# Four expert or tile numbers in one table word, and gate and up three pairs ahead, in a macaron mixture-of-experts block

## The chip, the cores and the metric

One Trainium2 chip, one NeuronCore, one launch. The metric is device time in microseconds (us); lower is better.

## The reference

The input is x, 1024 tokens of 256 features in f32. Three parts are added to it in turn: half of a mixture of experts (MoE), an RWKV-like attention and channel mix, and half of the same MoE again, each on a layer norm of x. Cut to what matters here, with `flat` the 1024 normed rows, 32 experts and 4 choices:

```python
scores = jnp.sqrt(jax.nn.softplus(flat @ router_w.T))
_, idx = jax.lax.top_k(scores + expert_bias, 4)
topv = jnp.take_along_axis(scores, idx, axis=1); topv /= topv.sum(-1, keepdims=True) + 1e-20
def body(acc, xs):                       # for each expert: wg, wu (128 x 256), wd (256 x 128)
    g = clip(flat @ wg.T, -7, 7); u = clip(flat @ wu.T, -7, 7)
    return acc + p[:, None] * (silu(g) * u @ wd.T)
out = scan over the experts + the same with a shared expert for every token
```

## The kernel before, in words

Each MoE (f = 0 and f = 1) runs only what was chosen. The 4096 choices are sorted by expert into 32 tiles of 128 slots. An expert's slots can begin or end inside a tile, so the work is a list of NPAIR = 63 pairs (tile, expert), and which pairs these are is known only on the chip. Two tables in on-chip memory hold them, one number for each pair: `e_tab` the expert, `t_tab` the tile. VectorE (DVE) makes them (L1084, L1085) from a count that TensorE (PE) makes out of `begun`, a 32 x 64 matrix of zeros and ones (L510). An engine that needs the numbers reads some of them into its registers with one instruction (`TENSOR_LOAD` in the order of instructions); an address is then made from a register.

For pair j the engines do:

- PE `turn_hid(j)` (L547): transposes the hidden rows of pair j into bank 4.
- PE `turn_x` (L522, for the first 32 pairs): transposes tile j + 4 of the gathered rows, in bank 0 or 1 by turns. GpSimd (POOL, L381) gathers the rows with indirect DMAs.
- PE `gate_up(j+2)` (L538): the products with the gate and up weights, two over the feature halves, in bank 2 or 3. The profile counts each f32 product as two matmuls, so this is four rows of 256 columns, and `down` is two.
- PE `down(j)` (L552): the product with the down weights, in bank 5 or 6.
- ScalarE (ACT): `copy_hid(j)` (L788) moves the transposed hidden rows out of bank 4, `keep_x` (L774) keeps the turned tile, `copy_x` (L784) copies the tile that the next `gate_up` needs, `silu(j+2)` (L792).
- DVE: `clip(j+2)` (L1111), `add_y(j)` (L1131), `gate(j+2)` (L1117, the product of silu and up).

Each engine runs its list in the order written, and semaphores tie the lists together: `down(j)` waits for `hidT_copied`, which `copy_hid(j)` sets; `turn_hid(j)` waits for `hid_ready`, which `gate(j)` sets. The pairs are written as 4 peeled pairs, a loop of 3 rounds of 8 pairs with `turn_x`, a loop of 4 rounds of 8 pairs without it, and 3 pairs at the end. At the head of the peeled pairs, of each round and of the end stands one table read: on PE 12 numbers (8 at the end, 4 ahead of the peeled pairs), on DVE 12, on ACT 8. Ahead of the pairs the first four tiles are turned and `gate_up(0)` and `gate_up(1)` run, with idle products (`warm`, L434) between. The shared expert's four down products (L569) stand at the end, one before the last `down`, three after it. When `add_y` of a pair is done, POOL scatters a finished tile to memory (L389); after the last scatter the rows are read back and summed into x.

## Time and profile before

| | |
|---|---|
| median of 3 runs | 461.22 us (460.94 to 461.69) |
| the profiled execution, its own time | 461.38 us |
| its span, first to last instruction | 459.6 us |
| mean granted clock of TensorE | 0.919 of full speed |
| busy: PE, PE weight loads, DVE, ACT, POOL | 383.4, 300.2, 303.2, 199.7, 185.8 us |
| the pairs of the first MoE, of the second | about 46 to 157 us, 325 to 435 us |

The engines' busy times are averages over stages with different limits. The profile counts only work on data as busy: table reads, register instructions and branches show as idle time of their engine, and where nothing else explains such idle time, its releaser reads "issue". PEld is the weight load that goes ahead of each matmul.

### The profile page before, as it was taken

To read this page: it belongs to the slowest core of one execution; us is meant where nothing else is said; L and a number is where in the kernel's file an instruction comes from. 1 tells how busy PE (TensorE), PEld (TensorE's weight loads), DVE (VectorE), ACT (ScalarE), POOL (GpSimd) and SP (SyncE) were. 2 spreads that over 40 slices of the span, in tenths; PEclk is the share of its full clock that TensorE was granted. 3 is DMA by queue.
4 is the path that set the end of the run, shared out by engine and by line. 5 is a ranking of instruction groups with operands and counts; after the bars stand their busy time and mean duration, and the time that the engine had idled before them with its cause. 6 is when DMAs were issued, how large, how long until landed. Compare 5 with 4: busy or idle time off the path is not lost.

```text
span 459.6 us, 7847 instructions
## 1 busy us (share of the span) xinstructions
PE 383.4 (83%) x2244; PEld 300.2 (65%) x2245; DVE 303.2 (66%) x825; ACT 199.7 (43%) x586; POOL 185.8 (40%) x202
## 2 busy tenths in 40 slices
PE   6995999999999708887999999867899999999900
PEld 6685787887877507353568657736688887777700
DVE  5489466677777659977116506588566767777737
ACT  1305366665545215446523433224366665455321
POOL 4027655523666527451002000125755531666625
PEclk9897699999999958989899999987699999999965
DMA  7973386550222272000000100010222210222284
GB/s 251 404 284 119 88 287 212 165 177 34 82 85 86 81 272 93 1 1 0 0 0 1 46 0 1 1 47 0 81 83 74 82 50 13 88 83 81 92 324 145
DMA packets 19418, 46.14 MB, mean 100 GB/s; under 512 B 3648, under 2 KB 7872, under 8 KB 19392
## 3 DMA queue, kind: packets, MB, share of 16 engines
q1 hardware_dynamic: 13248, 29.03, 18.0%
q0 software_dynamic: 6144, 16.79, 11.2%
q8 instruction: 13, 0.21, 0.2%
q14 instruction: 13, 0.11, 0.1%
HBM read 34.27 MB, written 11.53 MB: 100 GB/s over the span
## 4 chain that ended last, share of the span: by engine, by line
PE 66%; DVE 16%; DMA 5%; issue 5%; POOL 5%; ACT 2%; SPq 0%; DVEq 0%; POOLq 0%; ACTq 0%
PE bank L538 25%; PE bank L552 12%; PE bank L653 6%; PE bank L660 5%; DVE x_tok L1173 4%; PE bank L632 4%; PE bank L547 4%; PE bank L522 3%; DMA arena<-y_rows 3%; POOL arena L372 3%; PE bank L434 3%; DVE arena L996 2%; DMA arena<-n_rows,x_row 1%; DVE arena L1197 1%; PE bank L455 1%
## 5 line engine op out<-in xcount | busy, mean ns | idle before, releaser
L538 PE MATMUL bank<-w_gu,arena 128*128 x504 | 133.6, 389 | 0.2 <-ACT arena L784 0.2
L538 PEld LDWEIGHTS bank<-w_gu,arena 128*128 128x128 f32 x504 | 87.6, 194 | 11.7 <-ACT arena L784 1.0
L389 POOL DMA_INDIRECT y_rows<-arena,y_row x64 | 62.3, 973 | 62.5 <-DVE arena L1131 59.7
L381 POOL DMA_INDIRECT arena<-n_rows,x_row x64 | 62.1, 971 | 45.1 <-PE bank L522 38.5
L1111 DVE TENSOR_SCALAR arena<-bank 128x256 f32<-128x256 f32 x126 | 53.5, 425 | 38.8 <-PE bank L538 36.7
L1131 DVE SCALAR_TENSOR_TENSOR arena<-arena,again,bank 128x256 f32 x126 | 60.5, 480 | 25.4 <-PE bank L552 24.1
L552 PE MATMUL bank<-w_d,arena 128*128 x252 | 75.4, 381 | 0.7 <-ACT arena L788 0.7
L792 ACT ACTIVATE arena<-arena 128x128 f32<-128x128 f32 x126 | 39.0, 310 | 75.4 <-DVE arena L1111 75.2
L434 PE MATMUL bank<-upper,ones 128*128 128x128 bf16 x506 | 38.1, 246 | 20.0 <-DVE var_eps L1191 15.0
L362 POOL TENSOR_TENSOR rstd<-var_eps,neg_half 128x4 f32<-128x4 f32 (+1 forms) x11 | 11.6, 1060 | 104.1 <-DVE var_eps L964 92.2
L552 PEld LDWEIGHTS bank<-w_d,arena 128*128 128x128 f32 x252 | 47.5, 190 | 8.5 <-ACT arena L788 2.2
L784 ACT COPY arena<-arena 128x256 f32 x124 | 50.6, 408 | 0.0
L434 PEld LDWEIGHTS bank<-upper,ones 128*128 128x128 bf16 x506 | 36.3, 112 | 20.9 <-DVE var_eps L1191 15.4
L1117 DVE SCALAR_TENSOR_TENSOR arena<-arena,owned 128x128 f32<-128x128 f32 x126 | 43.7, 347 | 3.9 <-ACT arena L792 3.9
L547 PE MATMUL bank<-ident,arena 128*128 128x128 f32 x126 | 35.2, 279 | 9.2 <-issue 9.2
L788 ACT COPY arena<-bank 128x128 f32<-128x128 f32 x126 | 31.4, 250 | 12.8 <-PE bank L547 12.8
L1173 DVE SCALAR_TENSOR_TENSOR x_tok<-arena,prob,x_tok 128x256 f32<-128x256 f32 x48 | 26.1, 579 | 13.2 <-DMA arena<-y_rows 12.5
L547 PEld LDWEIGHTS bank<-ident,arena 128*128 128x128 f32 x126 | 17.7, 140 | 18.7 <-issue 14.3
L660 PE MATMUL bank<-w_val,arena 128*128 128x256 f32 x128 | 28.1, 379 | 0.0
L522 PE MATMUL bank<-ident,arena 128*128 128x128 f32 x128 | 26.3, 290 | 2.0 <-DMA arena<-n_rows,x_row 2.0
L774 ACT COPY arena<-bank 128x256 f32 (+1 forms) x64 | 23.9, 373 | 9.1 <-PE bank L522 9.1
L653 PE MATMUL bank<-arena,w_key 128*128 128x512 f32 x64 | 27.8, 592 | 0.0
(154 smaller groups left out, 481.9 us busy)
## 6 DMA issues: line engine op xcount, KB each, us to landing
w_gu<-in_wgu SPq DMA_DIRECT2D x16, 512.0 KB, 6.5
arena<-y_rows SPq DMA_DIRECT2D x16, 512.0 KB, 5.5
w_d<-in_wd SPq DMA_DIRECT2D x16, 256.0 KB, 7.4
n_rows<-n_tok SPq DMA_DIRECT2D x4, 512.0 KB, 5.9
w_sq<-in_wsq SPq DMA_DIRECT2D x5, 256.0 KB, 2.7
x_tok<-in_x SPq DMA_DIRECT2D x2, 512.0 KB, 4.1
arena<-n_rows,x_row POOLq DMA_INDIRECT x64, 2.8
w_key<-in_wkey SPq DMA_DIRECT2D x2, 512.0 KB, 3.7
```

The lines of the kernel that those rows point to most:

```text
L381: nc.gpsimd.indirect_dma_start(out=xs[:, s % XRING, :], out_offset=None, in_=n_dram, in_offset=bass.IndirectOffsetOnAxis(ap=x_row[:, s:s + ...
L389: nc.gpsimd.indirect_dma_start(out=y_dram, out_offset=bass.IndirectOffsetOnAxis(ap=y_row[:, s:s + 1], axis=0), in_=y_all[:, s, :], in_offs ...
L434: pe.matmul(bank[b][:, 0:P], ones[:], upper[:], start=True, stop=True)
L538: mm = pe.matmul(bank[2 + u][:, 0:2 * I], xsT[:, u, k, :], w_gu[:, bass.ds(e, 1), k, :], start=(k == 0), stop=(k == KD - 1))
L547: pe.transpose(bank[4][:, 0:P], hid[:, u, :], ident[:]).then_inc(hid_turned, 1)
L552: pe.matmul(bank[5 + u][:, 0:D], hidT[:, u, :], w_d[:, bass.ds(e, 1), :], start=True, stop=True) \
L653: mm = pe.matmul(bank[KEY_BANKS[n % 4]][:], w_key[:, k, b * P:(b + 1) * P], xc[:, 1, k, :], start=(k == 0), stop=(k == KD - 1))
L660: mm = pe.matmul(bank[b0 + t // 2][:, t % 2 * D:(t % 2 + 1) * D], kkT[:, c, t * P:(t + 1) * P], w_val[:, c, :], start=(c == 0), stop=(c == ...
L784: nc.scalar.copy(xsT[:, u:u + 1], xsT_all[:, bass.ds(t, 1)]).then_inc(xsT_copied, 1)
L1111: nc.vector.tensor_scalar(guc[:, u, :], bank[2 + u][:, 0:2 * I], -ALPHA, ALPHA, ALU.max, ALU.min).then_inc(clipped, 1)
L1131: nc.vector.scalar_tensor_tensor(out=y_t, in0=y_t, scalar=again[:, bass.ds(j, 1)], in1=bank[5 + u][:, 0:D], op0=ALU.mult, op1=ALU.add).the ...
L1173: ins = nc.vector.scalar_tensor_tensor(out=x_tok[:, t, :], in0=outputs, scalar=prob[:, t, k:k + 1], in1=x_tok[:, t, :], op0=ALU.mult, op1= ...
```

## The change

Four numbers of five bits are packed in one word, so each table has 16 words. Two ways of making and reading them change with that: the packed counts are made on PE by four small products of `begun` with powers of 32 (`field_one`), and each engine takes a number out of a word by a shift and a mask in its registers. On PE one word is read at the head of a group of pairs and the other words (two in a loop round) after the first `gate_up`; on ACT two words at the head; on DVE two words after the first `clip` and `gate`.

`gate_up` runs three pairs ahead (LEAD) in place of two: three stand ahead of the pairs, and none in the last three pairs. So `guc`, the clipped values, has four buffers, `down` goes round four banks (5, 6, 7, 1), `turn_x` keeps to bank 0 and waits until the tile before has been copied out, and `gate_up(j+3)` waits for `clip(j+1)`. DVE's order in a pair is now clip(j+3), gate(j+2), add_y(j). At the end the shared expert's products are spread between the last pairs' transposes and down products.

```diff
+FIELD, FIELDS = 5, 4
+WORDS = (NPAIR + 1) // FIELDS
+LEAD = 3
+Y_BANKS = (5, 6, 7, 1)
+SHARED_ORDER = (0, 2, 1, 3)
...
                 pe.matmul(bank[6][:, P:P + NPAIR + 1], ones_f[:], begun[:], start=True, stop=True)
+                begun_of = begun[:].rearrange("e (w n) -> e n w", n=FIELDS)
+                for n in range(FIELDS):
+                    pe.matmul(bank[6][0:1, 3 * P:3 * P + WORDS], field_one[:, n:n + 1], begun_of[:, n, :], start=(n == 0), stop=(n == FIELDS - 1))
...
-                def turn_x(s, r, loaded):
+                def turn_x(r, loaded, kept):
                     pe.wait_ge(xs_in[r], loaded)
+                    pe.wait_ge(xsT_kept, kept)
                     for k in range(KD):
-                        mm = pe.transpose(bank[s % 2][:, k * P:(k + 1) * P], xs[:, r, k * P:(k + 1) * P], ident[:])
+                        mm = pe.transpose(bank[0][:, k * P:(k + 1) * P], xs[:, r, k * P:(k + 1) * P], ident[:])
...
+                def number(words, n):
+                    return (words[n // FIELDS] >> (FIELD * (n % FIELDS))) & ((1 << FIELD) - 1)
...
-                def pairs(at, count, turn):
-                    e = experts_of(at, count + 4)
+                def pairs(at, word, count, turn):
+                    e = words_of(word, 1)
                     for v in range(count):
-                        turn_hid(at + v, v % 2)
+                        turn_hid(at + v, v)
                         if turn is not None:
-                            turn_x(v, v % XRING, turn + 16 * (v // XRING))
-                        gate_up(at + (v + 2), v % 2, e[4 + v])
-                        down(at + v, v % 2, e[2 + v])
+                            turn_x(v % XRING, turn + 16 * (v // XRING), at + (f * ST + v + 4))
+                        pe.wait_ge(clipped, at + (base + v + 2))
+                        gate_up(at + (v + LEAD), v + LEAD, number(e, v + LEAD))
+                        if v == 0:
+                            e = [e[0], *words_of(word + 1, count // FIELDS)]
+                        down(at + v, v, number(e, v))
...
-                for s in range(2):
-                    turn_x(s, s, nth(s))
-                for j in range(2):
-                    gate_up(j, j, e[2 + j])
-                    pe.wait_ge(xsT_kept, f * ST + j + 1)
-                    turn_x(2 + j, 2 + j, nth(2 + j))
-                    warm(8)
-                pairs(0, PEELED, nth(4))
+                for s in range(4):
+                    turn_x(s, nth(s), f * ST + s)
+                    if s == 3:
+                        pe.wait_ge(clipped, base + 1)
+                    if s != 1:
+                        gate_up(max(s - 1, 0), max(s - 1, 0), number(e, max(s - 1, 0)))
+                    warm(4)
+                pairs(0, 0, PEELED, nth(4))
...
-                e = experts_of(last - 2, 8)
-                turn_hid(last - 2, last % 2)
-                gate_up(last, last % 2, e[4])
-                down(last - 2, last % 2, e[2])
-                for j in range(last - 1, NPAIR):
-                    turn_hid(j, j % 2)
-                    if j < last:
-                        shared_down(f, 0)
-                    down(j, j % 2, e[j - last + 4])
-                for b in range(1, 4):
-                    shared_down(f, b)
+                rest = NPAIR - LEAD
+                e = words_of(rest // FIELDS, 1)
+                for n in range(LEAD):
+                    turn_hid(rest + n, rest + n)
+                    shared_down(f, SHARED_ORDER[n])
+                    down(rest + n, rest + n, number(e, n))
+                shared_down(f, SHARED_ORDER[LEAD])
...
-                        copy_x(at + (f * ST + v + 4) if keep else ST * (f + 1), (v + 1) % 2, t[v])
-                        silu(at + (v + 2), v % 2)
+                        copy_x(at + (f * ST + v + 5) if keep else ST * (f + 1), (v + 1 + LEAD) % 2, number(t, v))
+                        silu(at + (v + 2), (v + 2) % 4)
...
                     for v in range(count):
-                        clip(at + (v + 2), v % 2)
-                        add_y(at + v, v % 2, t[1 + v], first and v == 0)
-                        gate(at + (v + 2), v % 2)
+                        clip(at + (v + LEAD), (v + LEAD) % 4)
+                        gate(at + (v + 2), (v + 2) % 4)
+                        if v == 0:
+                            t = words_of(word, count // FIELDS)
+                        add_y(at + v, v % 4, number(t, v), first and v == 0)
```

How the change stands on PE, in three pieces. In them `TENSOR_LOAD` is a table read, `REGISTER_ALU` and `ISA` are register instructions (an ISA row can also be a wait), `bank<-ident,arena` is a transpose, `bank<-w_gu,arena` gate and up, `bank<-w_d,arena` down.

First, the head of the second loop on PE (the rounds without `turn_x`), before; the branch from the loop's end comes back to the table read:

```order
L594 UNCONDITIONAL_BRANCH
L594 ISA
L530 TENSOR_LOAD e_tab
L546 REGISTER_ALU
L547 MATMUL bank<-ident,arena 128x128 [waits hid_ready]
L536 ISA
L538 MATMUL bank<-w_gu,arena 128x256 [waits xsT_copied]
L538 ISA
L538 MATMUL bank<-w_gu,arena 128x256
L552 ISA
L552 MATMUL bank<-w_d,arena 128x256 [waits hidT_copied]
```

The same place on PE after the change, from the table read of one word to that of two:

```order
L543 TENSOR_LOAD e_tab
L563 ISA
L564 MATMUL bank<-ident,arena 128x128 [waits hid_ready]
L580 REGISTER_ALU
L553 ISA [waits clipped]
L555 REGISTER_ALU
L555 ISA
L555 MATMUL bank<-w_gu,arena 128x256 [waits xsT_copied]
L555 ISA
L555 MATMUL bank<-w_gu,arena 128x256
L543 ISA
L543 TENSOR_LOAD e_tab
```

The head keeps a table read, of one word; the second read has moved between the first gate and up products and the first down product, and register instructions have come in ahead of gate and up.

Second, a pair inside a round of the second loop on PE, before:

```order
L547 MATMUL bank<-ident,arena 128x128 [waits hid_ready]
L536 ISA
L538 MATMUL bank<-w_gu,arena 128x256 [waits xsT_copied]
L538 ISA
L538 MATMUL bank<-w_gu,arena 128x256
L552 ISA
L552 MATMUL bank<-w_d,arena 128x256 [waits hidT_copied]
```

And a pair of the same loop after the change:

```order
L564 MATMUL bank<-ident,arena 128x128 [waits hid_ready]
L553 ISA [waits clipped]
L555 REGISTER_ALU
L555 ISA
L555 MATMUL bank<-w_gu,arena 128x256 [waits xsT_copied]
L555 ISA
L555 MATMUL bank<-w_gu,arena 128x256
L569 REGISTER_ALU x2
L569 ISA
L569 MATMUL bank<-w_d,arena 128x256 [waits hidT_copied]
```

No product has come or gone; one wait and three register instructions have come into the pair (another pair of the round has four).

## Rows read from the trace of the kernel before

**Rows 1.** The page: chain that ended last by engine; PEld group of turn_hid.

```profile
PE 66%; DVE 16%; DMA 5%; issue 5%; POOL 5%; ACT 2%; SPq 0%; DVEq 0%; POOLq 0%; ACTq 0%
...
L547 PEld LDWEIGHTS bank<-ident,arena 128*128 128x128 f32 x126 | 17.7, 140 | 18.7 <-issue 14.3
```

**Rows 2.** PE timeline, turn_hid of chosen pairs: start us, us, engine, line [idle before].

```profile
59.39 0.27 PE L547 MATMUL bank<-ident,arena 128*128 128x128 f32 x1
61.49 0.33 PE L547 MATMUL bank<-ident,arena 128*128 128x128 f32 x1 [0.31 <-issue]
63.25 0.27 PE L547 MATMUL bank<-ident,arena 128*128 128x128 f32 x1
...
86.86 0.27 PE L547 MATMUL bank<-ident,arena 128*128 128x128 f32 x1
...
90.92 0.27 PE L547 MATMUL bank<-ident,arena 128*128 128x128 f32 x1
...
100.67 0.27 PE L547 MATMUL bank<-ident,arena 128*128 128x128 f32 x1
...
106.02 0.27 PE L547 MATMUL bank<-ident,arena 128*128 128x128 f32 x1
...
113.06 0.27 PE L547 MATMUL bank<-ident,arena 128*128 128x128 f32 x1
...
117.06 0.27 PE L547 MATMUL bank<-ident,arena 128*128 128x128 f32 x1
...
150.24 0.27 PE L547 MATMUL bank<-ident,arena 128*128 128x128 f32 x1
...
152.04 0.30 PE L547 MATMUL bank<-ident,arena 128*128 128x128 f32 x1 [0.24 <-issue]
...
153.56 0.27 PE L547 MATMUL bank<-ident,arena 128*128 128x128 f32 x1
```

**Rows 3.** Timeline of PE's weight loads at two heads of rounds.

```profile
89.19 0.14 PEld L547 LDWEIGHTS bank<-ident,arena 128*128 128x128 f32 x1 [0.95 <-issue]
...
115.53 0.14 PEld L547 LDWEIGHTS bank<-ident,arena 128*128 128x128 f32 x1 [1.30 <-issue]
```

**Rows 4.** PEld's waits, pairs of the first and second MoE: total, times, longest.

```profile
PEld bank L547 <- issue: 7.2, 7, 1.3
...
PEld bank L547 <- issue: 7.1, 7, 1.3
```

**Rows 5.** Timeline of the pair ahead of the head at 115.53 us.

```profile
113.17 1.03 PE L538 MATMUL bank<-w_gu,arena 128*128 x4
...
113.50 0.25 ACT L788 COPY arena<-bank 128x128 f32<-128x128 f32 x1
...
114.03 0.59 PE L552 MATMUL bank<-w_d,arena 128*128 x2
```

**Rows 6.** Timeline, second MoE: the last table write and PE's first load behind it.

```profile
323.13 0.29 DVE L1085 SCALAR_TENSOR_TENSOR t_tab<-cb,pair_no 1x64 int32<-1x64 f32 x1
...
323.83 1.63 PEld L434 LDWEIGHTS bank<-upper,ones 128*128 128x128 bf16 x16 [0.63 <-issue]
```

**Rows 7.** Timeline, start of the second MoE.

```profile
326.19 0.37 ACT L810 COPY arena<-bank 128x256 f32<-128x256 f32 x1 [2.80 <-PE bank L522]
...
327.25 0.69 PE L522 MATMUL bank<-ident,arena 128*128 128x128 f32 x2 [1.10 <-DMA arena<-n_rows,x_row]
...
327.73 1.92 PE L538 MATMUL bank<-w_gu,arena 128*128 x4
...
334.35 0.27 PE L547 MATMUL bank<-ident,arena 128*128 128x128 f32 x1
```

**Rows 8.** Window table, same start: PE, PEld, DVE, ACT, POOL busy, PE clock, DMA.

```profile
325.00:329.00 4.00, 2.90 (x14) 2.25 (x13) 2.33 (x9) 1.02 (x3) 3.09 (x4) 0.50 0.30 86
```

**Rows 9.** PE timeline: the last down product of the first MoE.

```profile
155.60 0.70 PE L552 MATMUL bank<-w_d,arena 128*128 x2 [0.35 <-ACT arena L788]
```

**Rows 10.** Timeline: a small f32 product on PE; DVE's copy of the counts.

```profile
30.60 0.24 PE L488 MATMUL bank<-cnt_rep,upper_e 32*32 32x32 f32 x2
...
322.64 0.22 DVE L1081 COPY cb<-bank 128x64 f32<-128x64 f32 x1
```

More of the change, by code:

```diff
@@ L770, in mixture, with keep_x, words_of, number @@
                     nc.scalar.activation(sh_g[:, half, :], sh_g[:, half, :], ACT.Silu).then_inc(sh_silu, 1)
-                def keep_x(s, u):
+                def keep_x(s):
                     act.wait_ge(xs_turned, s + (f * ST + 1))
-                    nc.scalar.copy(xsT_all[:, bass.ds(s, 1)], bank[u][:, 0:D].rearrange("p (a k c) -> p a k c", a=1, k=KD)).then_inc(xsT_kept, 1)
-                def tiles_of(at, count):
+                    nc.scalar.copy(xsT_all[:, bass.ds(s, 1)], bank[0][:, 0:D].rearrange("p (a k c) -> p a k c", a=1, k=KD)).then_inc(xsT_kept, 1)
+                def words_of(word, count):
                     return nc.values_load_multi_w_load_instructions(
-                        t_tab[0:1, bass.ds(at, count)], engines=(mybir.EngineType.Activation,), min_val=0, max_val=ST - 1,
-                        skip_runtime_bounds_check_because="a tile's number is a count of at most ST - 1 boundaries")[1]
+                        t_tab[0:1, bass.ds(word, count)], engines=(mybir.EngineType.Activation,), min_val=0, max_val=(1 << FIELD * FIELDS + 1) - 1,
+                        skip_runtime_bounds_check_because="four fields of five bits and a carry")[1]
+                def number(words, n):
+                    return (words[n // FIELDS] >> (FIELD * (n % FIELDS))) & ((1 << FIELD) - 1)
                 def copy_x(kept, u, t):
@@ L791, in silu, with pairs @@
                     act.wait_ge(clipped, j + (base + 1))
[L792 to L796 removed]
+                    nc.scalar.activation(sg[:, u % 2, :], guc[:, u, 0:I], ACT.Silu).then_inc(silu_done, 1)
+                def pairs(at, word, count, keep):
+                    t = words_of(word + 1, count // FIELDS)
                     for v in range(count):
@@ L1116, in gate, with words_of, number @@
                     dve.wait_ge(silu_done, j + (base + 1))
-                    nc.vector.scalar_tensor_tensor(out=hid[:, u, :], in0=sg[:, u, :], scalar=owned[:, bass.ds(j, 1)], in1=guc[:, u, I:2 * I],
+                    nc.vector.scalar_tensor_tensor(out=hid[:, u % 2, :], in0=sg[:, u % 2, :], scalar=owned[:, bass.ds(j, 1)], in1=guc[:, u, I:2 * I],
                                                    op0=ALU.mult, op1=ALU.mult).then_inc(hid_ready, 1)
-                def tiles_of(at, count):
+                def words_of(word, count):
                     return nc.values_load_multi_w_load_instructions(
-                        t_tab[0:1, bass.ds(at, count)], engines=(mybir.EngineType.DVE,), min_val=0, max_val=ST - 1,
-                        skip_runtime_bounds_check_because="a tile's number is a count of at most ST - 1 boundaries")[1]
+                        t_tab[0:1, bass.ds(word, count)], engines=(mybir.EngineType.DVE,), min_val=0, max_val=(1 << FIELD * FIELDS + 1) - 1,
+                        skip_runtime_bounds_check_because="four fields of five bits and a carry")[1]
+                def number(words, n):
+                    return (words[n // FIELDS] >> (FIELD * (n % FIELDS))) & ((1 << FIELD) - 1)
                 def add_y(j, u, t, first=False):
@@ L1130, in add_y @@
                     dve.wait_ge(y_done, j + (base + 1))
-                    nc.vector.scalar_tensor_tensor(out=y_t, in0=y_t, scalar=again[:, bass.ds(j, 1)], in1=bank[5 + u][:, 0:D],
+                    nc.vector.scalar_tensor_tensor(out=y_t, in0=y_t, scalar=again[:, bass.ds(j, 1)], in1=bank[Y_BANKS[u]][:, 0:D],
                                                    op0=ALU.mult, op1=ALU.add).then_inc(y_added, 1)
-                for j in range(2):
-                    clip(j, j)
-                    gate(j, j)
@@ L1150, in mixture @@
-                t = tiles_of(last - 2, 4)
-                clip(last, last % 2)
-                add_y(last - 2, last % 2, t[1])
-                gate(last, last % 2)
-                add_y(last - 1, (last - 1) % 2, t[2])
-                add_y(last, last % 2, t[3])
-                for b in range(4):
-                    dve.wait_ge(sh_y_done, 4 * f + b + 1)
+                clip(0, 0)
+                clip(1, 1)
+                gate(0, 0)
+                clip(2, 2)
+                gate(1, 1)
@@ L1159, in mixture @@
+                rest = NPAIR - LEAD
+                t = words_of(rest // FIELDS, 1)
+                gate(NPAIR - 1, (NPAIR - 1) % 4)
+                for n in range(LEAD):
+                    add_y(rest + n, (rest + n) % 4, number(t, n))
+                for n, b in enumerate(SHARED_ORDER):
+                    dve.wait_ge(sh_y_done, 4 * f + n + 1)
                     xv = x_tok[:, 2 * b:2 * b + 2, :].rearrange("p t d -> p (t d)")
```

93 lines of the change are left out of this document (47 added, 46 removed).

## The prediction

> **What bounds the kernel now.** I read the chain that ended last first: 66% of the span is PE's [rows 1], and two long stretches of it are the pairs of the two MoEs. So the next view was the order of time on PE there, by one product that comes once a pair, `turn_hid`. Inside a round its starts lie evenly: 1.625 us apart with `turn_x` (90.92 to 100.67 is six pairs), 1.408 us without (106.02 to 113.06 is five) [rows 2]. A pair without `turn_x` is filled by its products: 0.11 for `turn_hid` (113.06 to 113.17), 0.86 for gate and up (to 114.03), and the rest, 0.44, down [rows 2, 5]. The table of waits has no idle time of PE inside rounds [rows 4]; there PE sets the pace, and DVE and ACT follow.
>
> At the heads of the rounds the even step breaks, and the releaser is "issue": PE waits for no data that the profile shows. Each loss is the time over the head less the ordinary steps [rows 2]:
>
> - into the first loop: 59.39 to 63.25 is 3.86, less 2 x 1.625: 0.61
> - rounds 2 and 3 of it (shown 86.86 to 90.92): 4.06 less 3.25: 0.81 each
> - into the second loop: 100.67 to 106.02 is 5.35, less 1.625 and 2 x 1.408: 0.91
> - its other three rounds (shown 113.06 to 117.06): 4.00 less 2.82: 1.18 each
> - the end: 150.24 to 153.56 is 3.32, less 2.82: 0.50
>
> That is 0.61 + 1.62 + 0.91 + 3.54 + 0.50 = 7.2 us for an MoE. The wait table has the same 7 waits in both MoEs, 7.2 and 7.1 us, and the page 14.3 in all [rows 1, 4]. So about 14 us is there to be had, if all of the stall goes.
>
> **What the stall is made of.** Before each head the last thing PE's list waits for is `hidT_copied`, for `down`. In the pair ahead of the head at 115.53 that copy ends at 113.75, 0.69 after its `turn_hid` [rows 2, 5]; PE's next weight load starts at 115.53 [rows 3], 1.78 later. If the list goes on from the copy, then the down product, the branch, the read of 12 numbers and the first register instructions take 1.78, while PE has work left for 114.47 - 113.75 = 0.72. The same sum elsewhere, always from `turn_hid` + 0.69 [rows 2]: into the first loop, 12 numbers and no branch back, 60.08 to 61.49 is 1.41; at the end, 8 numbers, 150.93 to 152.04 is 1.11. And at the start of the second MoE 4 numbers are read and the first load starts 0.41 after the table was written (323.42 to 323.83) [rows 6]. So the time falls with the count: 0.30 for the four numbers from 12 to 8, 0.70 for the next four with the down product in it: 0.075 to 0.175 a number. I take 0.08, near the cleaner pair; the branch back is then 1.78 - 1.41 = 0.37.
>
> TensorE's queue is 64 deep and other instructions can be queued while the sequencer works on a control instruction (the Trainium skill, Advanced Engine Details and Errata, Engine Queue Depths and Sequencer Loop). By that rule the read would lie under queued products and cost nothing; the idle rows at the heads do not agree, unless the stall is something other than the read, and that is a rival below.
>
> **The change, part by part.**
>
> The head of a round reads 1 word in place of 12 numbers: 11 x 0.08 = 0.88 less. Losses of 0.81, 0.91 and 0.61 would be gone and 1.18 would fall to 0.30. I leave 0.15 for each round of the first loop and 0.2 into the second, since more register instructions now stand between the read and gate and up; 0.1 into the first loop; 0.3 three times; 0.1 at the end (7 numbers fewer, 0.56 against 0.50). Left: 0.1 + 0.3 + 0.2 + 0.9 + 0.1 = 1.6. Gain 7.2 - 1.6 = 5.6 an MoE. Bounds: nothing left is 7.2; with 0.05 a number (under the clean pair) some 3.9.
>
> The second read, two words behind gate and up, is covered by the 0.86 of that product [rows 5]; its price is at most the 0.41 that four numbers and a semaphore took [rows 6]. Without the cover it would cost up to 0.41 in each of 8 groups, 3.3 an MoE.
>
> Register instructions: three or four more in each of 63 pairs on PE. The trace has no row for one; I bound it by zero and by the 0.08 of a number. 3 x 0.08 = 0.24, covered by the 0.72 of products that PE still has when the copy arrives. Taken at nothing; uncovered it is 15 us an MoE.
>
> The new waits: `gate_up(j+3)` for `clip(j+1)`, which follows a product that lies a whole pair back; `turn_x` for a copy that ACT makes in the pair before; both hidden by that pair (1.4 to 1.6). Were `turn_x` late, the transpose, gate and up and down behind it on PE would be late. ACT's `copy_x` now waits for the `keep_x` just ahead of it, not for the one of a pair ago: some 0.1 to 0.2, in an engine that holds 2% of the chain [rows 1]. DVE's list has the same three operations; `gate` comes a pair earlier than needed, and `add_y` only POOL waits for.
>
> The start. Before, `gate_up(0)` at 327.73 stood behind the second tile's gather (PE idle 1.10), though its own tile was copied at 326.56 [rows 7]. Now it starts at once, 1.1 earlier, but one gate and up more runs ahead of the pairs: 0.86 at the full clock, 1.7 at half, and the granted clock there is 0.50 [rows 8]. That is -0.25 to +0.6 until `turn_hid(1)` (334.35 now), and each tile's turn now waits for the copy of the one before out of a single bank, a few tenths not all under idle products. I take +0.5 an MoE.
>
> The end. The last down product starts 3.56 after the third last `turn_hid` (152.04 to 155.60, with 0.35 of waiting) [rows 2, 9]; now two full steps, a transpose and a shared product as large as gate and up: 2.82 + 0.97 = 3.79. The shared products left behind it lie beside the scatter. +0.2 an MoE.
>
> The table. Four products like that of 0.24 [rows 10], 0.96 at most; DVE comes to the counts without waiting [rows 10], and one word in place of four numbers gives 0.24 back. Between -0.2 and +0.7; I take +0.1.
>
> Sum: 2 x (-5.6 + 0.5 + 0.2 + 0.1) = -9.6. The profiled execution took 461.38, so 451.8; the median of the runs is 0.16 below it: **451.6 us**.
>
> **The rivals.**
>
> - *All of the stall goes* (the read is dearer per number, up to 0.175, and the start costs nothing because its products close up): 461.2 - 14.4 = 447. The 0.70 from 8 to 4 numbers speaks for it, the branch's 0.37 against. 16%.
> - *Register work sets PE's pace.* Three more instructions and a wait in each pair, with 0.72 of cover. Each 0.01 us beyond the cover is 1.26 us over 126 pairs; at 0.05 it ends at 458, and from 0.076 the gain is gone and it is slower. For it: PE's issue is what stalls now, and the second pair after a head is still a little long. Against: no idle time inside rounds. 10%.
> - *A read costs the same whatever it reads.* Then each head stalls as before, and the second read adds what 0.86 doesn't cover: its fixed price would be near 1.1 and it stands ahead of `down`, some 0.4 in 16 groups: 461.2 + 6.4 + 1.6 = 469, slower. It decides as soon as one word costs over about 0.9. Against it stand the 0.41 and the 1.11 [rows 2, 6]. 4%.
> - *The change doesn't do what it says:* the stall is the break in the list itself, the branch and the first instructions behind it, and not the read. Then nothing goes, and start, end and table cost 1.6: 462.8. A compare-and-branch takes about 108 ns (the Trainium skill, Advanced Engine Details and Errata, Control Flow Timing); by an estimate from that the branch would be a tenth of the 1.18. Against it in rows: into the first loop there is no branch back, and 0.61 is lost all the same. 4%.
>
> **How the numbers follow.** The forecast has 66%, its own range 448.5 to 455. No change that can be measured is within 0.2%, 0.9 us. Slower: the last two rivals and 3 of the register rival's 10, 11%; faster 86%; between, 3%. The range goes from 446.5 (all of the stall) to 457.5 (register work at 0.05).
>
> **What would show it.** Idle time "issue" of `turn_hid`'s weight loads falls from 14.3 to about 3; two steps over a head without `turn_x` take 3.1, not 4.0. The steps inside rounds stay 1.625 and 1.408: longer ones would show register work or the single bank. No new idle time ahead of down products; that would be the second read. `turn_hid(1)` of the second MoE comes some 0.5 later behind its first `turn_x`. It would be wrong if heads kept 0.8 to 1.2.

## The result: 2.3 us faster, a quarter of the forecast

The changed kernel takes 459.08 us (median of 20 runs, 457.62 to 461.88), the kernel before 461.37 (20 runs) beside it: a ratio of 0.995, 95% interval 0.9936 to 0.9964. Forecast were 451.6, with 446.5 to 457.5 as range. The direction held; the size did not, by 7.5 us. The profiled execution took 460.36.

The page of the changed kernel, against [rows 1]: the chain by engine, then groups of instructions, with the idle time before them at the end of the row.

```profile
PE 69%; DVE 17%; DMA 5%; POOL 3%; issue 3%; ACT 3%; SPq 0%; DVEq 0%; ACTq 0%
...
L555 PEld LDWEIGHTS bank<-w_gu,arena 128*128 128x128 f32 x504 | 86.8, 192 | 17.6 <-issue 3.2
...
L1161 DVE SCALAR_TENSOR_TENSOR arena<-arena,again,bank 128x256 f32 x126 | 60.6, 481 | 21.8 <-issue 9.3
...
L569 PEld LDWEIGHTS bank<-w_d,arena 128*128 128x128 f32 x252 | 46.6, 190 | 11.0 <-issue 5.1
```

The waits of PE's weight loads in the pairs of the first MoE (total, times, longest), against [rows 4]:

```profile
PEld bank L569 <- issue: 2.4, 7, 0.4
PEld bank L564 <- issue: 2.1, 6, 0.4
PEld bank L555 <- issue: 1.6, 6, 0.3
```

Before there was one stall at a head, ahead of `turn_hid`, 7.2 us an MoE. That one has shrunk to 2.1 us; over both MoEs it is 4.6, where about 3 was forecast. But two have come in beside it: ahead of gate and up (L555) and ahead of `down` (L569). The three together are 6.1. The starts of `turn_hid` over two heads say the same, against [rows 2]:

```profile
72.93 0.27 PE L564 MATMUL bank<-ident,arena 128*128 128x128 f32 x1
74.66 0.32 PE L564 MATMUL bank<-ident,arena 128*128 128x128 f32 x1
76.96 0.27 PE L564 MATMUL bank<-ident,arena 128*128 128x128 f32 x1
...
112.49 0.27 PE L564 MATMUL bank<-ident,arena 128*128 128x128 f32 x1
...
116.16 0.27 PE L564 MATMUL bank<-ident,arena 128*128 128x128 f32 x1
...
123.19 0.27 PE L564 MATMUL bank<-ident,arena 128*128 128x128 f32 x1
124.60 0.27 PE L564 MATMUL bank<-ident,arena 128*128 128x128 f32 x1
126.18 0.32 PE L564 MATMUL bank<-ident,arena 128*128 128x128 f32 x1
128.23 0.27 PE L564 MATMUL bank<-ident,arena 128*128 128x128 f32 x1
```

With `turn_x` a head loses 76.96 - 72.93 - 3.25 = 0.78 (0.81 before); without, 116.16 - 112.49 - 2.82 = 0.85 or 128.23 - 124.60 - 2.82 = 0.81 (1.18 before). Summed over every head the first MoE loses 5.0 and the second 5.5 us, 10.5 in all. Before it was 14.4 by the prediction's sum (13.9 with each head read by itself), and 3.2 were forecast to be left; the 7.3 between 10.5 and 3.2 are nearly the whole miss. Inside rounds the steps are the old ones (116.16 to 123.19: five of 1.406).

**The row that the prediction missed.** It says of the register work that "the trace has no row for one", and it works a read's price out from gaps. The view of a single source line lists the sequencer's own instructions too, as engine PEldq. Of the kernel before, the line that reads the table and the branch of the second loop (duration in ns, least, median, most; first and last start):

```profile
L530 PEldq TENSOR_LOAD <-e_tab x20: 337/854/1049, 44.3 to 429.1; - x20
...
L594 PEldq COMPARE_BRANCH  x8: 76/208/209, 113.9 to 429.0; - x8
```

And of the changed kernel: the same line for all reads, then that line and those between `turn_hid` and `down` at the head at 126 us.

```profile
L543 PEldq TENSOR_LOAD <-e_tab x36: 303/312/672, 44.3 to 428.0; - x36
...
L543 PEldq TENSOR_LOAD <-e_tab x1: 305/305/305, 125.7 to 125.7; - x1
...
L580 PEldq ALU_OP  x1: 36/36/36, 126.2 to 126.2; - x1
L553 PEldq FUSED_REGOPS  x1: 61/61/61, 126.3 to 126.3; - x1
L555 PEldq ALU_OP  x1: 36/36/36, 126.4 to 126.4; - x1
L555 PEldq FUSED_REGOPS  x2: 46/46/46, 126.5 to 126.7; - x2
L543 PEldq TENSOR_LOAD <-e_tab x1: 547/547/547, 126.9 to 126.9; - x1
L569 PEldq ALU_OP  x1: 32/32/32, 127.5 to 127.5; - x1
L569 PEldq FUSED_REGOPS  x1: 46/46/46, 127.6 to 127.6; - x1
```

The engine's side of that head, with ACT's copy that the `down` ahead of it waited for:

```profile
124.91 0.27 ACT L808 COPY arena<-bank 128x128 f32<-128x128 f32 x1 [0.56 <-PE bank L564]
...
126.17 0.14 PEld L564 LDWEIGHTS bank<-ident,arena 128*128 128x128 f32 x1 [0.41 <-issue]
...
126.62 0.73 PEld L555 LDWEIGHTS bank<-w_gu,arena 128*128 128x128 f32 x4 [0.30 <-issue]
...
127.69 0.30 PEld L569 LDWEIGHTS bank<-w_d,arena 128*128 128x128 f32 x2 [0.35 <-issue]
```

Laid side by side these account for most of the head. The copy ends at 125.18. The list goes on through the branch; a read of one word takes 0.305 from 125.7, and `turn_hid`'s load starts at 126.17. Four register instructions (126.2 to 126.5; 36, 61, 36 and 46 ns, 0.18 together) stand in the 0.30 before gate and up's load, 126.62, and a fifth at 126.7 between its two halves; the other 0.12 has no row. Then the second read: two words take 0.547 from 126.9 to 127.45, two more register instructions follow, and `down`'s load starts at 127.69, though the load before it ended at 127.35. So 12 plain numbers took 0.85 to 1.05, but one word takes 0.31 and two take 0.55: 0.85 in all, as much as before. The kernel is faster all the same, since part of the second read lies under gate and up: of its 0.55 and two register instructions, 0.35 shows as idle time.

### The profile page after: what moved, and what is told of

The parts are those of the page before. It is cut to its first block, busy times and chain, and to the rows that moved or that the text cites. A ratio compares the mean times of both kernels' runs of the same rounds, so it can differ in the third digit from the quotient of the medians.

```text
span 458.6 us, 8797 instructions
## 1 busy us (share of the span) xinstructions
PE 388.3 (85%) x2260; PEld 299.5 (65%) x2261; DVE 305.1 (67%) x825; ACT 213.2 (46%) x588; POOL 185.7 (41%) x205
## 4 chain that ended last, share of the span: by engine, by line
PE 69%; DVE 17%; DMA 5%; POOL 3%; issue 3%; ACT 3%; SPq 0%; DVEq 0%; ACTq 0%
PE bank L555 25%; PE bank L569 13%; PE bank L669 6%; PE bank L676 5%; DVE x_tok L1204 4%; PE bank L648 4%; PE bank L564 3%; PE bank L535 3%; DMA arena<-y_rows 3%; POOL arena L381 3%; PE bank L443 2%; DVE arena L1021 2%; DVE bn L976 2%; DVE arena L1228 1%; PE bank L464 1%
## 5 line engine op out<-in xcount | busy, mean ns | idle before, releaser
L555 PE MATMUL bank<-w_gu,arena 128*128 x504 | 133.7, 388 | 2.1 <-ACT arena L830 0.9
L555 PEld LDWEIGHTS bank<-w_gu,arena 128*128 128x128 f32 x504 | 86.8, 192 | 17.6 <-issue 3.2
L569 PE MATMUL bank<-w_d,arena 128*128 x252 | 76.4, 385 | 0.1
L808 ACT COPY arena<-bank 128x128 f32<-128x128 f32 x126 | 33.4, 265 | 56.4 <-PE bank L564 54.1
L569 PEld LDWEIGHTS bank<-w_d,arena 128*128 128x128 f32 x252 | 46.6, 190 | 11.0 <-issue 5.1
L676 PEld LDWEIGHTS bank<-w_val,arena 128*128 128x128 f32 x128 | 24.2, 190 | 3.7 <-issue 0.5
```

Source lines behind the costliest of these rows:

```text
L555: mm = pe.matmul(bank[2 + u % 2][:, 0:2 * I], xsT[:, u % 2, k, :], w_gu[:, bass.ds(e, 1), k, :], start=(k == 0), stop=(k == KD - 1))
L569: pe.matmul(bank[Y_BANKS[u % 4]][:, 0:D], hidT[:, u % 2, :], w_d[:, bass.ds(e, 1), :], start=True, stop=True) \
L676: mm = pe.matmul(bank[b0 + t // 2][:, t % 2 * D:(t % 2 + 1) * D], kkT[:, c, t * P:(t + 1) * P], w_val[:, c, :], start=(c == 0), stop=(c == ...
```

## The experiments

Times are medians beside runs of the kernel before on the same chip; across chips only ratios are compared (0.001 is 0.46 us).

**Is it the second read, the list three ahead, or the order of the loop?** `one_read` takes the three words in one read; `packed_lead2` is the kernel before with packed numbers on TensorE and nothing else new; `lead3_plain` the changed kernel with plain numbers; `rotated` turns TensorE's loops round, so that a read lies ahead of `down`, and writes the last round of each loop out straight.

```
# one_read
-                    e = words_of(word, 1)
+                    e = words_of(word, 1 + count // FIELDS)
...
-                        if v == 0:
-                            e = [e[0], *words_of(word + 1, count // FIELDS)]
# packed_lead2 (before)
-                    e = experts_of(at, count + 4)
+                    e = experts_of(word, 1 + count // FIELDS)
# lead3_plain
-                e_tab[:], counts, ...
+                e_tab[:, 2:NPAIR + 3], cb[0:1, :], ...
-                    e = words_of(word, 1)
+                    e = words_of(at, count + LEAD)      # reads e_tab[at + 2 ...]
# rotated
+                    e = words_of(word, 1 + count // FIELDS)
+                    for v in range(count):
+                        down(at + v, v, number(e, v))
+                        ahead(at + (v + 1), ...)        # turn_hid, turn_x, gate_up three ahead
```

> The changed kernel, but PE reads the three words of a group in one read at its head, none behind gate and up. Theory A (right behind a head PE's list has no lead, so branch, both reads and the register instructions lie one after the other; a read costs some 0.3 and 0.08 for each word): idle time ahead of the down product, 0.35 to 0.41, goes, that of the hidden transpose grows by 0.15 to 0.2; the loss at a head without tile transposes falls from 0.85 to 0.65, time 459.1 - 3 = 456. Rival B (a read costs the same whatever it reads): the loss falls by a whole read, to 0.45, time 453.5. Rival C (the register instructions hold the down product up, not the read): the loss stays 0.85, time 459.

Measured: 463.8 us, ratio 1.0023 (1.0004 to 1.0042). Slower than the changed kernel, which no theory gave. Reading two of the words apart, partly under gate and up, is worth 0.7% by the ratios.

> The kernel before with packed expert words on PE alone, three words in one read at each head, gate and up two pairs ahead as before. Theory A: 9 numbers fewer in a read, less 0.7, two or three register instructions more, plus 0.2: the loss at a head without tile transposes falls from 1.18 to 0.7, time 461.4 - 6 = 455. Rival E (the lead is what gained): no better than before, 461 to 462. Rival B (a read costs the same whatever it reads): 461 to 463.

Measured: 463.7, 1.004 (1.0019 to 1.0061). Missed by 9 us: packing alone loses.

> The changed kernel with plain expert numbers on PE, 11 in one read at each head (tile numbers stay packed on ACT and DVE). Theory A: the read costs 10 x 0.08 more at the head, the second read and the shift and mask go; idle time of the hidden transpose at a head back to 1.2 to 1.3, none ahead of the down product, loss 1.1, time 461 to 462. Rival E (the third pair ahead is what gained the 2 us): 458 to 459.

Measured: 507.07, 1.0977 (1.0938 to 1.1017). Missed by 45 us, and the most telling of the four: eleven numbers, one fewer than before, read at 2.64 us.

> The changed kernel with PE's loops turned round: a round begins with the read of three words and the down product, and ends with gate and up of the pair that comes next, so branch and read stand where PE's list is ahead by one gate and up product (the last round of each loop is written out). Theory A: branch and read then lie under about a microsecond of products; the loss at heads falls from 0.57 to 0.85 to about 0.1, time 459.1 - 8 = 451. Rival D (the break in the list itself stalls PE, wherever it stands): losses stay above 0.5, time 457 to 459.

Measured: 457.82, 0.991 (0.9877 to 0.9943). Near D's number, and only in part by D's mechanism: the stall moved ahead of `down`; by `turn_hid`'s starts in the first MoE the heads behind a branch back still lose 0.5 to 1.0, the two that were written out straight 0.38 and 0.28.

**What sets a read's price: how many numbers, the count, or the start?** Reads of the kernel before with other counts (`count + 12`, `count + 5` in place of `count + 4`), and with the table written and read one place further on. `rotated_plain` is `rotated` with 12 plain numbers from multiples of four.

```
# before_20, before_13
-                    e = experts_of(at, count + 4)
+                    e = experts_of(at, count + 12)      # count + 5
# before_shift
-                nc.vector.tensor_scalar(e_tab[:, 2:NPAIR + 3], ...
+                nc.vector.tensor_scalar(e_tab[:, 3:NPAIR + 4], ...
-                        e_tab[0:1, bass.ds(at, count)]
+                        e_tab[0:1, bass.ds(at + 1, count)]
# rotated_plain (rotated)
-                    e = words_of(word, 1 + count // FIELDS)
+                    e = words_of(at, count + 4)         # plain numbers, pair j at place j
```

> The kernel before, with 20 numbers read at each round's head in place of 12; the eight more are not used. Start and count stay multiples of four. Theory P (the prediction's: a read costs 0.08 for each number): 8 x 0.08 = 0.64 more at 14 heads, 9 in all, 470. Theory G (numbers from a start and in a count that are multiples of four are read in fours, and only those that are not go one at a time at about 0.3): a four costs at most what the three fours of before cost at a head, 1.0 / 3 = 0.33, so two more cost 0.2 to 0.66 at a head, 464 to 470, and if a four is nearer to 0.1 than to 0.3 then 464. Theory L (a read has one fixed price of about 1, whatever it reads): 461 to 462.

Measured: 468.16, 1.0134 (1.0114 to 1.0155). Theory L falls; P's 470 and G's 464 to 470 are not told apart.

> The kernel before, with 13 numbers read at each round's head in place of 12, from the same starts; the one more is not used. Theory P (0.08 a number): 14 x 0.08 = 1.1, 462.5. Theory L (fixed price): 461 to 462. Theory C (a count that is no multiple of four is read one at a time, at about 0.3): 13 x 0.3 = 3.9 where 12 cost about 1.0, so 2.9 more at 14 heads, 41 in all, 502. Theory S (what counts is the start): no change, 461 to 462. A fourth way, fours first and then the one left over: 0.3 more at 14 heads, 466.

Measured: 463.63, 1.0042 (1.0021 to 1.0063). Theory C falls. The fourth way, fours and then the one left over, gave 466, too much; its mechanism is the one that the reads bear out below (a median of 1.11 for thirteen numbers, 0.85 for twelve).

> The kernel before, with the table of experts written one place further on and read from one place further on: the same 12 numbers, but the read starts at no multiple of four. Theory P, theory L and theory C (the count alone): no change, 461 to 462. Theory S (a start that is no multiple of four makes the read go one number at a time): 12 x 0.3 = 3.6 in place of 1.0 at 14 heads, 36 in all, 498.

Measured: 511.11, 1.1046 (1.1015 to 1.1077): the same twelve numbers, one place further on, cost 49 us. The start counts; theory S gave 498, 13 too few.

> The turned-round kernel (down, then turn_hid, turn_x and gate_up three ahead), with TensorE's expert numbers plain: 12 of them read at a head, from a start and in a count that are multiples of four, no words, no shifts or masks on TensorE; VectorE's and ScalarE's tile numbers stay packed. Theory G: the 12 cost about as much as the three words did, about 1, and the shifts and masks behind a head (0.3 to 0.4 at each) go: 14 x 0.35 = 5 under the turned-round kernel's 457.8, 453. Theory P (0.08 a number, so 12 cost 0.72 more than 3): 14 x 0.72 = 10 over, 468. Theory L: 453 to 457.

Measured: 455.42, 0.9848 (0.9816 to 0.9879): twelve plain numbers do no worse than three words (0.991 in `rotated`), so theory P falls.

**Is the start all?** `one_read_aligned` gives every round a block of four places, three words and one unused, so that its three words start at a multiple of four; `after_plain` is `lead3_plain` with the numbers from place 0 on and 12 read; `rotated_all_plain` takes packing out of every engine; `masked` is the kernel before with an AND for each number.

```
# one_read_aligned (one_read)
-                    e = words_of(word, 1 + count // FIELDS)
+                    e = words_of(4 * block, 1 + count // FIELDS)
# after_plain (lead3_plain)
-                    e = words_of(at, count + LEAD)      # from place at + 2
+                    e = words_of(at, count + 4)         # from place at
# rotated_all_plain (rotated_plain), ScalarE; VectorE reads words_of(at, count)
-                    t = words_of(word + 1, count // FIELDS)
+                    t = words_of(at + 4, count)
# masked (before)
-                        gate_up(at + (v + 2), v % 2, e[4 + v])
+                        gate_up(at + (v + 2), v % 2, e[4 + v] & (E - 1))
```

> The kernel one_read (the changed kernel with its three words read in one go at a round's head), but the table of words is laid out in blocks of four, three words and one unused for each round, so that every read starts at a multiple of four; VectorE writes it in three operations in place of one. Theory S (a read whose start is no multiple of four takes its numbers one at a time at about 0.3, an aligned one takes 0.42 for eight more, 0.05 each): three words cost 0.16 in place of 0.9 at 14 heads, 10 in all, 463.8 - 10 = 453.5; the shifts and masks behind the read stay. Rival W (what one_read pays at a head is the shifts and masks and the loss of PE's list, not the read): no change, 463 to 464.

Measured: 465.13, 1.0084 (1.0056 to 1.0112). Theory S falls: an aligned start did nothing for three words.

> The kernel lead3_plain (three pairs ahead, plain numbers, one read at a round's head), but the numbers stand one to a place from the table's beginning, so that the head's read is of 12 numbers from a multiple of four; before it was of 11 from two past one. Theory S: 12 x 0.05 = 0.6 at a head in place of 11 x 0.3 = 3.3, 2.7 x 14 = 38 under 507, and a bit more as the numbers at the entry and the end are read aligned too; about 455 to 467, and against one_read_aligned's 453.5 the plain numbers cost 9 x 0.05 x 14 = 6 more and save the shifts and masks, 0.3 x 14 = 4: 456. Rival D (plain numbers three ahead are dear by themselves, however they are read): stays at 500 to 507.

Measured: 461.11, 0.9995 (0.9978 to 1.0011), 45 us under `lead3_plain` by the ratios. Rival D falls. With plain expert numbers, then, the rest of the change, the third pair ahead among it, brings nothing beyond the noise.

> The kernel rotated_plain with VectorE's and ScalarE's tile numbers plain too, read from multiples of four (eight at a time), and the small products, the words and their tables taken out; three pairs ahead and the turned-round order stay. Theory S: VectorE's first sum behind a head no longer stands 0.7 for its two words, and the shifts and masks on both engines go; TensorE's steps do not wait for these, so 454.5 to 455.4 (rotated_plain 455.4). Rival V (VectorE's late sum holds up TensorE through the banks): 0.2 to 0.3 at each of 14 heads, 451 to 452.5.

Measured: 452.92, 0.983 (0.9796 to 0.9865). Between theory S and rival V, and by the ratios too near `rotated_plain` to tell them apart.

> The kernel before with each expert number masked (an AND with 31, which changes no value) ahead of its use: two more register instructions for a pair on TensorE's list, the same reads. Theory N (taken in the prediction: register instructions cost nothing where PE has its list ahead): 461 to 462.5. Theory R (they are in the open behind a head, where the list has no lead, at 0.08 to 0.15 each, three or four of them until the list is ahead again): 0.3 to 0.5 at 14 heads, 465.5 to 469.

Measured: 464.7, 1.0079 (1.0053 to 1.0106). Theory R nearly; but part of it lies inside the rounds, where steps without `turn_x` came to alternate between 1.41 and 1.47.

**Numbers in fours.** Start and count together explain all of these if the read goes in operations: four numbers at once where four are left from a start that is a multiple of four, else one. That was tested by reading more: a fourth, empty word; and 15 against 16 numbers. `rotated_four` puts the four words into the turned-round kernel. `reuse_four` reads the first four plain numbers of a group alone and uses them for all of its pairs: it leaves out the other experts' numbers, and so computes most pairs with a wrong expert, with the same work on every engine.

```
# four_words (one_read_aligned)
-                    e = words_of(4 * block, 1 + count // FIELDS)
+                    e = words_of(4 * block, 4)
# rotated_four (rotated_all_plain; packed blocks for TensorE alone)
-                    e = words_of(at, count + 4)
+                    e = words_of(4 * word, 4)
# before_15, before_16
-                    e = experts_of(at, count + 4)
+                    e = experts_of(at, count + 7)       # count + 8
# reuse_four (after_plain)
-                    return words[n]
+                    return words[n % 4]
...
-                    e = words_of(at, count + 4)
+                    e = words_of(at, 4)
```

> The kernel one_read_aligned (465.1) with four words read at each round's head in place of three: the fourth is a place of the table that holds nothing and is not used. Everything else stays. Theory G (a read is done in operations: from a start that is a multiple of four, four numbers to an operation; all other numbers one to an operation; an operation costs 0.2 to 0.4 at a head, by before_20's 0.42 for two and lead3_plain over after_plain's 3.3 for eight): one operation in place of three at 14 heads, 6 to 11 less, 454 to 459: reading more would be faster. Rival W (the shifts and masks and the lost list are what is paid, not the read): 465 to 466.

Measured: 457.67, 0.992 (0.9887 to 0.9954): 7.6 us less by the ratios for reading one word more. Rival W falls.

> The kernel before with 15 numbers read at a head in place of 12, from the same starts. Theory G: three fours and three single numbers, six operations in place of three: 3 x 0.2 to 0.4 x 14 = 8 to 17 more, 470 to 478. Rival (0.05 for each number of an aligned read): 3 x 0.05 x 14 = 2, 463.5.

Measured: 471.19, 1.0189 (1.0156 to 1.0222). As theory G has it; the rival's 463.5 falls.

> The kernel before with 16 numbers read at a head in place of 12, from the same starts. Theory G: four operations in place of three: 0.1 to 0.4 x 14 = 1.4 to 5.6 more, 463 to 467, so less than with 15 numbers. Rival (0.05 a number): 4 x 0.05 x 14 = 3, 464, more than with 15.

Measured: 464.62, 1.0054 (1.0036 to 1.0072): sixteen numbers are 6.6 us cheaper than fifteen, and as dear as thirteen.

The reading line of five of these kernels, one after the other, shows it without any theory of the heads. Three words from a multiple of four (`one_read_aligned`):

```profile
L543 PEldq TENSOR_LOAD <-e_tab x20: 312/774/1013, 44.4 to 432.8; - x20
```

Four words from a multiple of four (`four_words`):

```profile
L544 PEldq TENSOR_LOAD <-e_tab x20: 328/336/550, 44.4 to 424.1; - x20
```

Fifteen numbers (`before_15`):

```profile
L530 PEldq TENSOR_LOAD <-e_tab x20: 338/1576/1904, 44.3 to 439.3; - x20
```

Sixteen (`before_16`):

```profile
L530 PEldq TENSOR_LOAD <-e_tab x20: 342/1110/1277, 44.0 to 432.3; - x20
```

Twelve from no multiple of four (`before_shift`):

```profile
L530 PEldq TENSOR_LOAD <-e_tab x20: 1002/2873/3457, 44.0 to 478.5; - x20
```

Counted in such operations the medians lie on a line: 1 operation 0.31 to 0.34, 2 (two words) 0.55, 3 (three words, or twelve numbers) 0.77 to 0.85, 4 (thirteen or sixteen) 1.11, 5 (`before_20`) 1.37, 6 (fifteen) 1.58, 11 (`lead3_plain`) 2.64, 12 (`before_shift`) 2.87. From 1 to 12 that is (2.87 - 0.34) / 11 = 0.23 for one more. Shorter reads of the same lines fit: in the second MoE of `before_shift` four numbers took 1.00 (the least value of its row) and eight, which is what the head of the peeled pairs reads and not twelve, 1.93. Single reads do stray: in the kernel before twelve numbers took 0.85 to 0.87 in the first loop and 0.90 to 1.05 at the heads behind a branch back in the second, and eight took 0.59 to 0.60 at the head of the peeled pairs but 0.78 to 0.79 at the end; what lengthens them is not shown. That the hardware or the build really splits reads so is an inference from these durations.

The Trainium skill has a price for reading registers from HBM: some 200 ns a register, in bulk too (the Trainium skill, Runtime: NRT & Kernel Launch, Instruction fetch mechanics). These reads are from an on-chip table. There the 0.23 of a number read singly is near that figure; read in bulk it is not, as four aligned numbers took 0.34 together, 0.085 each.

> The kernel rotated_all_plain (452.9) with packed expert numbers for TensorE, laid out in blocks of four words, one block read at each round's head; VectorE's and ScalarE's tile numbers stay plain. Theory G: one operation in place of three, 6 to 11 less, and shifts and masks on TensorE, which cost the kernel before 3.4 as masks alone (masked): 445 to 450. Rival W: 452.9 + 3.4 = 456.

Measured: 451.01, 0.9774 (0.9732 to 0.9816). The fastest version: 10.7 us under the kernel before in the same runs, and by the ratio 8 under the changed one. It ended a little above theory G's 445 to 450, and rival W's 456 falls.

**The rest of the loss at a head.**

> The kernel after_plain (three pairs ahead, plain numbers, loops in the changed kernel's own order) with only the first four numbers of the twelve read at a head, and these used again for the round's other pairs, so the experts of two thirds of the pairs are not the right ones; the work on every engine has the same shape. One read operation and no shifts or masks. Theory Q (what four_words, 457.7, still loses at a head is 0.22 for the one read ahead of the head's turn_hid and 0.43 for the shifts and masks between it and the first gate_up): the 0.43 goes at 14 heads, 6 in all, 451.5 to 454. Rival (the loop's end and the lost list cost that, whatever is computed): 457 to 458.

Measured: 453.29, 0.9826 (0.9788 to 0.9863), as theory Q has it. The waits of the weight loads of `four_words` in the first MoE's pairs, and then of `reuse_four`:

```profile
PEld bank L565 <- issue: 2.3, 6, 0.5
PEld bank L556 <- issue: 1.6, 6, 0.3
```

```profile
PEld bank L564 <- issue: 2.1, 6, 0.4
```

In `four_words` the stall ahead of `down` is gone, since the second read is. In `reuse_four`, without shifts and masks, the one ahead of gate and up goes too. What is left is 0.4 in the weight loads, most of it under products that still run; the head's `turn_hid` starts at 122.85 there and the next ones at 124.47 and 125.88:

```profile
121.25 0.27 PE L564 MATMUL bank<-ident,arena 128*128 128x128 f32 x1
...
122.85 0.32 PE L564 MATMUL bank<-ident,arena 128*128 128x128 f32 x1
...
124.47 0.27 PE L564 MATMUL bank<-ident,arena 128*128 128x128 f32 x1
...
125.88 0.27 PE L564 MATMUL bank<-ident,arena 128*128 128x128 f32 x1
```

124.47 - 121.25 - 2.82 = 0.40 is lost there, half of what the changed kernel loses. From the second `turn_hid` to the last, both MoEs together, the pairs take 197.35 us in the kernel before, 194.02 in the changed one, 191.39 in `four_words`, 188.16 in `reuse_four` and 185.19 in `rotated_four`. So 2.6 us of the changed kernel's pairs is the way it reads, and 3.2 the shifts and masks, which by the waits lies at the heads.

`rotated_four` differs from `reuse_four` in the loop's form, and besides in its packed words and in the plain tile numbers of the other engines. What the form is worth by itself stands in `after_plain` and `rotated_plain`, which differ in nothing else: 0.9995 against 0.9848, some 7 us. In `rotated_four` the weight loads of `down` wait 1.4 us for issue in the first MoE's pairs and 0.7 in the second's. At the heads of the two rounds that are written out straight, the steps are the ordinary 1.63 and 1.41, with a read of four words and shifts and masks still there. The Trainium skill has it that instructions queue up to 64 deep on TensorE and that others are queued while the sequencer works on a control instruction (the Trainium skill, Advanced Engine Details and Errata, Engine Queue Depths and Sequencer Loop); those two heads agree with it. At the heads behind a branch back in the changed kernel not enough was queued to hide the reads: those of 0.31 and 0.55 left the weight loads idle for 0.41 and 0.35. How much of that is the branch itself was not isolated; its row takes 0.21.

## Why the prediction missed, by its own steps

**The price of a read: the first step that failed.** "0.08 a number" divided 0.30, the difference between reads of twelve and of eight numbers, by four. The 0.30 is about what one operation costs, but by luck: of the two reads that were compared, the rows have 0.873 for the twelve and 0.782 for the eight at the end, 0.09 apart. And the unit was wrong. An operation carries four numbers there, and a lone word is an operation as well. So "11 x 0.08 = 0.88 less" for one word in place of twelve numbers is 0.55 to 0.74 by the rows (0.854 or 1.049 less 0.305), and that part did come: `turn_hid`'s stall fell from 7.2 to 2.1 in the first MoE. No row of the kernel before could tell a price by the number from one by four, as it reads only four, eight or twelve from a multiple of four. `TENSOR_LOAD`'s 337 for four and 854 for twelve give (854 - 337) / 8 = 65 ns a number, near the 0.08, and by that line a lone word would have cost 0.14. It cost 0.305; that took a run with another count to see.

**"The second read is covered by the 0.86 of gate and up": the step that cost most.** Wrong twice. It costs 0.547, not at most 0.41, since two words are two operations. And gate and up covers little: its load goes out only when the sequencer gets there, with the list empty, so that the read starts 0.3 after it and ends 0.1 behind the load's end. The prediction named this as the sign to look for, idle time ahead of `down`; it is there in 7 of 7 heads, 2.4 us in the first MoE and 5.1 over both, where the sum had nothing.

**"Register instructions taken at nothing".** Right inside rounds of this kernel, where steps stayed 1.625 and 1.408. Wrong behind a head, where the 0.72 of cover is already spent: 36 to 61 ns each by the rows, four of them before gate and up where one stood, 0.30 of idle time at a head; 3.2 us by `reuse_four`. With gate and up two pairs ahead they were not free inside rounds either: in `packed_lead2` and `masked` many of the steps of 1.41 grew, by up to 0.1. The forecast of 0.15 to 0.3 left at a head allowed for one of three stalls.

**Smaller terms.** Start: 324.85 to 334.16 is 9.31 from the first `turn_x` to `turn_hid(1)` in the second MoE, 8.83 before, so +0.48 for +0.5; in the first MoE only +0.06. The granted clock over these stretches rose in both, from 0.74 to 0.83 in the second and from 0.63 to 0.74 in the first, so it does not tell why the two differ. The rows of the changed kernel:

```profile
324.85 0.64 PE L535 MATMUL bank<-ident,arena 128*128 128x128 f32 x2
...
334.16 0.27 PE L564 MATMUL bank<-ident,arena 128*128 128x128 f32 x1
```

End: +0.17 up to the last scatter for +0.2. Table: the first `turn_x` of the first MoE did not move (46.48, 46.50 before) for +0.1. ACT's `copy_x` waits 0.19 to 0.26 a pair behind `keep_x`, in slack, for a forecast of 0.1 to 0.2. Not foreseen was VectorE's own read: `add_y` behind a head waits 0.7 for issue. `rotated_all_plain` against `rotated_plain` puts the tile numbers' packing at 0.002 by the ratios, within what the two intervals allow.

**The rivals.** None gave 459 for its reason. "A read costs the same whatever it reads" was nearest in mechanism: a lone word does cost what four numbers cost, but not what twelve do. "Register work sets PE's pace" gave 458, but the pace inside rounds did not change. For the rival of the branch, the row of the kernel before has 208 ns where the loop goes round and 76 where it ends; the 108 ns that the prediction took from the Trainium skill (Advanced Engine Details and Errata, Control Flow Timing) is half of the former, and the measurement decides. The prediction's own 0.37 for the branch back was nearer: with the register instructions at its sides (L594, 32 and 73 ns) it is 0.31.

**Open.** Between the last scatter of the first MoE and the first `turn_x` of the second, the changed kernel's profiled execution took 169.2 us, the one before 168.1. The other kernels two ahead took 167.6 to 169.1 there, those three ahead 167.6 to 170.0, so the spreads overlap. Whether the change has a part in that is not settled. Nor do the runs show why misaligned reads lose more in the time of the kernel (0.39 a head and operation in `before_shift`) than by their own rows (0.23).

## What to carry to other kernels

Ask the view of the reading line for the sequencer's own rows before working a price out of gaps; and where a kernel's reads are all of one kind, time one of another count and start before trusting a price for each number. In these runs a table read went as if by operations: lay a loop's numbers out in aligned fours and read whole fours, even if one is empty (0.34 for four words, 0.77 for three). Behind a loop's branch TensorE had little or nothing queued, so what stood between the read and the first products, a second read (0.35 idle), shifts and masks (0.30), was paid; leave it out, or turn the loop so that a product stands ahead of it, and write a round out straight where that can be done.

## What was unexpected of the hardware

- The same twelve numbers, read from one place further on, take 2.87 us in place of 0.85, and the kernel 49 us more.
- Four words are read in 0.34 us, three in 0.77; sixteen numbers in 1.11, fifteen in 1.58.
- Masks that cost 32 to 46 ns each on the sequencer made the kernel before 3.4 us slower, partly inside rounds that had shown no idle time.
- The branch back of a loop takes 208 ns on TensorE's sequencer, 76 where the loop ends (second loop of the kernel before).
